# Four weight differences from VectorE to GpSimd, and one block's statistics ahead of a division

## The diff under test

The differences of experts 5 to 8 are computed by GpSimd, once the 18 routing steps of block 0 are done, and counted on a semaphore of their own (`w_late`), for which TensorE waits at these experts. VectorE's loop over them is gone. The statistics of block 1 stand ahead of the last attention division in place of behind it.

```diff
-    w_own = sem("wx_hi_of_vector")
+    w_own, w_late = sem("wx_hi_of_vector"), sem("wx_lo_of_gpsimd")
...
-    RG, NOWN = 2, 3
+    RG, NOWN, NLATE = 2, 3, 5
...
         scores_done(pool)
         pool.sem_inc(hl_done, R)
+        pool.wait_ge(route, NROUTE)
+        for e in range(NLATE, NE1):
+            pool.wait_ge(w_hi, e - NOWN + 1)
+            nc.gpsimd.tensor_tensor(wxl[:, e, :], wx[:, e, :], wxh[:, e, :], ALU.subtract).then_inc(w_late, 1)
         rstd_of(1)
         turns(pool, item)
...
         weights_lo(4)
+        norm_stats(1)
         divide_second()
-        norm_stats(1)
         weighted(0, 0)
         weighted(0, 1)
         residual_second()
         normalised(1)
-        for e in range(5, NE1):
-            weights_lo(e)
         turns(dve, item)
...
                 pe.wait_ge(gu_free, m + 1)
-                pe.wait_ge(w_lo, e + 1)
+                if e < NLATE:
+                    pe.wait_ge(w_lo, e + 1)
+                else:
+                    pe.wait_ge(w_late, e - NLATE + 1)
```

## What the kernel has to compute

```python
x = x + tanh(g_xattn) * attention(ctx, ctx, layernorm(x))     # 16 heads, 154 keys, relative bias, causal
h = layernorm(x)                                              # 4096 rows of 256
scores = sigmoid(h @ gate_w.T)                                # 8 experts; 2 of 4 groups, then 4 experts are chosen
cw = chosen scores / their sum * 2.5                          # (row, expert), 0 where not chosen
g, u = einsum('nh,ehi->eni', h, Wg), einsum('nh,ehi->eni', h, Wu)     # I = 128
routed = einsum('enh,ne->nh', einsum('eni,eih->enh', silu(g) * u, Wd), cw)
x = x + tanh(g_ffn) * (routed + silu(h @ Wg_s) * (h @ Wu_s) @ Wd_s)
```

## Baseline

| | |
|---|---|
| time, median of 3 runs | 638.78 us (636.84 to 639.2) |
| profiled execution | 637.0 us, span 635.2 us |
| granted TensorE clock, mean | 0.978 |
| busy: PE, PEld | 573.6 us (90%), 451.9 us (71%) |
| busy: DVE, ACT, POOL | 420.9 us (66%), 290.7 us (46%), 197.0 us (31%) |
| the chain that ended last | PE 74%, DVE 13%, issue 5%, ACT 3%, DMA 2% |
| POOL between 279.24 and 314.59 us | idle (35.35 us) |
| last routing step of block 0 on DVE | 303.01 to 303.23 us |
| xn, four normalisations of block 0 (from 279.74 us; POOL idle from 279.24 us) | 1.38 us |

### Profiler output for the unedited kernel

The page is one execution under the profiler, slowest core; times in us unless marked ns, Lnnn a source line. Parts: engine busy times, 40 slices in busy tenths (PEclk is TensorE's granted clock), DMA queues, the critical chain, the costliest instruction groups (busy, mean ns, idle before and its releaser), DMA issues.

```text
span 635.2 us, 10542 instructions
## 1 busy us (share of the span) xinstructions
PE 573.6 (90%) x3232; PEld 451.9 (71%) x3232; DVE 420.9 (66%) x884; ACT 290.7 (46%) x549; POOL 197.0 (31%) x199
## 2 busy tenths in 40 slices
PE   3647978899989999888989999999999999999997
PEld 3436745566557655544768888888888888888886
DVE  5396659875997688755777557466474754746454
ACT  3443578446855695477324342242423334233222
POOL 4155015500542045200123333224243242333223
PEclk9777999899999999999999999999999999999999
DMA  5883345435443535541510312203222032121320
GB/s 179 189 203 106 83 88 131 96 81 111 109 116 92 110 98 117 163 156 38 142 46 2 108 60 84 83 0 100 66 72 69 25 100 66 51 69 48 102 67 33
DMA packets 43585, 58.13 MB, mean 92 GB/s; under 512 B 8448, under 2 KB 25856, under 8 KB 43520
## 3 DMA queue, kind: packets, MB, share of 16 engines
q1 hardware_dynamic: 42464, 55.90, 32.4%
q10 hardware_dynamic: 1088, 1.84, 1.3%
HBM read 33.13 MB, written 6.11 MB: 62 GB/s over the span
## 4 chain that ended last, share of the span: by engine, by line
PE 74%; DVE 13%; issue 5%; ACT 3%; DMA 2%; SPq 1%; ACTq 1%; POOL 0%; DVEq 0%; POOLq 0%
PE py L1674 16%; PE pg L1658 16%; PE pu L1658 15%; PE smax L1010 4%; DVE mx L731 3%; PE oT L1077 3%; PE work L984 3%; PE work L1092 3%; PE oT L1081 3%; PE sT L1057 2%; DVE sx L746 2%; PE sT L1056 2%; PE pm L1628 1%; PE work L946 1%; PE pm L1620 1%
## 5 line engine op out<-in xcount | busy, mean ns | idle before, releaser
L1321 POOL TENSOR_TENSOR hl<-sg,hh 128x512 fp32r<-128x512 f32 x72 | 94.0, 1306 | 209.7 <-ACT hh L1366 209.7
L622 ACT ACTIVATE ex<-sT 128x512 f32<-128x512 f32 (+1 forms) x160 | 92.4, 593 | 75.1 <-PE sT L1057 53.3
L1360 ACT ACTIVATE sg<-pg 128x512 f32<-128x512 f32 x72 | 43.1, 598 | 181.6 <-PE pu L1658 181.5
L1674 PE MATMUL py<-split,hh 128*128 128x256 f32 x576 | 113.9, 282 | 0.1
L731 DVE TENSOR_REDUCE mx<-smax 128x2 f32<-128x308 f32 x187 | 81.1, 472 | 27.1 <-PE smax L1010 25.7
L1674 PEld LDWEIGHTS py<-split,hh 128*128 128x128 f32 x576 | 93.3, 189 | 3.9 <-issue 0.5
L1658 PE MATMUL pu<-x2h,split 128*128 128x512 f32 x288 | 90.5, 395 | 0.0
L1658 PE MATMUL pg<-x2h,split 128*128 128x512 f32 x288 | 90.3, 394 | 0.0
L1674 PE MATMUL py<-split,hl 128*128 128x256 f32 x288 | 80.6, 282 | 0.0
L1658 PEld LDWEIGHTS pu<-x2h,split 128*128 128x128 f32 x288 | 54.1, 188 | 13.0
L1500 DVE TENSOR_TENSOR sg<-cwb,sg 128x512 f32<-128x512 f32 x64 | 56.9, 891 | 8.9 <-DMA cwb<-cwt_d 6.3
(11 more groups left out here) (162 smaller groups left out, 953.1 us busy)
## 6 DMA issues: line engine op xcount, KB each, us to landing
cwb<-cwt_d SPq DMA_DIRECT2D x64, 256.0 KB, 3.4
qs<-qh SPq DMA_DIRECT2D x56, 128.0 KB, 2.5
ks<-km SPq DMA_DIRECT2D x16, 231.0 KB, 3.1
qs<-ql SPq DMA_DIRECT2D x28, 128.0 KB, 2.5
at<-rden_d SPq DMA_DIRECT2D x56, 64.0 KB, 2.3
out<-x SPq DMA_DIRECT2D x7, 512.0 KB, 4.5
wx<-in_wx SPq DMA_DIRECT2D x9, 384.0 KB, 7.4
x<-in_x SPq DMA_DIRECT2D x3, 1024.0 KB, 13.7
```

Source lines behind the costliest of these rows:

```text
L622: nc.scalar.activation(ex[:, g % 2, i % 5, q0:HALF], ST[i % 2][:, q0:HALF], ACT.Exp).then_inc(exp_s, 1)
L1321: nc.gpsimd.tensor_tensor(hl[:, i % R, :], sg[:, i % R, :], hh[:, i % R, :], ALU.subtract).then_inc(hl_done, 1)
L1360: nc.scalar.activation(sg[:, i % R, :], PG[i % RG][:], ACT.Silu).then_inc(sg_s, 1)
L1674: return nc.tensor.matmul(PY[j // 2][:, (j % 2) * D:(j % 2 + 1) * D], ha[:, i % R, j * P:(j + 1) * P], wa[:, e, 2 * C * I:XW], start=first ...
```

## Timing with the edit

| | before | after |
|---|---|---|
| time, median of 9 runs each | 639.16 us (636.3 to 640.19) | 635.8 us (634.69 to 637.7) |
| profiled execution, span | 635.2 us | 635.9 us |

A forecast was written before the change was run, and what follows sets the result against it. The prediction took TensorE to bound the kernel nearly everywhere (90% busy). Waits of 2.4 us at most, less 1.0 us of contention, gave 1.4 us gained: likeliest 637.5 us against 638.78, range 635.4 to 639.6.

The forecast's parts named there:

- The four differences leave the path: Second transposes of block 1: VectorE's four weight differences (3.55 us) no longer precede the remainder; TensorE's 1.93 us wait goes.
- The statistics help by what they do to GpSimd: Block 1's normalisations: GpSimd's hidden remainders come some 1.8 us earlier and end before them, saving 1.4 us of 2.77.
- Contention holds the division up: Last attention division: GpSimd and VectorE take turns, so it begins 0.5 to 2 us late; about 1 us taken.
- The sum: Turn from attention to experts: TensorE waits of 0.48 + 1.93 = 2.4 us at most, less 1.0 contention, 1.4 us gained.
- GpSimd's price: Four 128x768 differences on GpSimd take about 7.8 us, from 303.3 to roughly 311, long before expert 5 is needed.
- The strongest way to the other side: GpSimd's differences delay the reciprocals or stretch VectorE's operations; division 3 to 4 us late, gain lost, about 640 us.

## Afterwards

### Why the prediction was right in its direction and small in its size

The main cause of the measured gain: at the turn from attention to experts, two delays on VectorE's queue that TensorE stood behind are gone. The four weight differences (3.55 us) no longer stand ahead of the remainder that the second transposes of block 1 need, and with the statistics ahead of the division GpSimd's two hidden differences (`hl`) no longer run beside the four normalisations, which fell from 2.77 to 1.38 us. Against this, GpSimd's new work holds VectorE up by about 0.5 us. The trace prices all of it together at 2.14 us gained (21.64 to 19.50 us between the last routing step of block 0 and expert 4's first product), and everything behind is unchanged. The measured ratio gives 2.7 us, with 1.6 to 3.8 as its interval; the runs can't say whether anything was gained beyond the 2.14 us.

1. **The four differences leave the path: right.** Before, VectorE worked on them for 3.55 us ahead of the remainder on which the second transposes wait, and TensorE waited 1.93 us. After, that wait is 0.04 us and the second transposes follow the first by 2.06 us, the time that ScalarE's copy and VectorE's remainder need; TensorE's own products ahead of them end 0.04 us earlier. With only the differences moved the stretch shrank by 1.31 us, and the ratio of the times was 0.9967 (0.9941 to 0.9992).

2. **The statistics help by what they do to GpSimd: right, and shown alone.** The forecast said that putting them ahead of the division doesn't end the residual earlier, but lets GpSimd's two hidden differences finish before the four normalisations, which then take 1.4 us and not 2.77. With the statistics moved and all differences left on VectorE they took 1.37 us, and the stretch shrank by 1.17 us. With the order left as it was and the differences moved, they took 2.76 us, with GpSimd working from 317.97 to 320.55 beside them. (The forecast gave the statistics 1.82 us, from 312.59 to 314.43; that is 1.84 us.)

3. **Contention holds the division up: right in kind, mis-sized.** The forecast let the two engines take turns at VectorE's differences 3 and 4 and at the statistics, gave 0.5 to 2 us of delay at the division and took 1.0. The last output projection starts 0.75 us later. Difference 3 on VectorE took 1.93 us in place of 0.95: begun at 308.79, it ended 0.8 us behind the end of GpSimd's second difference at about 309.9, and GpSimd's third then took 2.58 us where the first had taken 1.82. So each waits for the whole instruction of the other. With the differences moved and the order left, the first half of the division was hit in the same way: 1.10 us in place of 0.69. The statistics, which the forecast had among those held up, weren't: they read one tensor and ran in 1.39 us against 1.40, and two products of VectorE that take one operand from PSUM ran beside GpSimd in 1.29 us, as before. With GpSimd's differences left out the stretch was 18.98 us: contention costs 0.52 us. The projection was 0.22 us late even then, as the division waited for its DMA, 3.94 us in place of 3.77; what lengthens the DMA isn't shown. The Trainium skill, SBUF — State Buffer, section "Who interferes with whom", says of two such instructions: the port pair that VectorE and GpSimd share is an exclusive lock, and a VectorE instruction with two SBUF inputs contends with a GpSimd instruction that reads SBUF, while one with at most one SBUF input outside the two-port modes doesn't. The trace agrees with that rule in each of the cases above. The section also has `tensor_scalar` among those that can contend, which the normalisations' 2.77 and 1.37 us bear out.

4. **The sum: two terms were mis-sized, both to the same side.** The gain was summed from TensorE's idle times ahead of the first and the second transposes, 0.48 + 1.93 = 2.4 us, "at most". The second held; the first was mis-sized. Cut by starts it is 0.24 (projection to down product) + 0.73 (to the first transposes) + 1.92 (to the second) = 2.89 us: TensorE's idle rows leave out that a product behind a wait can't overlap with the one ahead of it (322.70 starts before the products ahead of it end at 322.86, where before 0.48 us lay between), and that the down product of expert 0 starts sooner behind the projection (4.95 us and not 5.19). The loss was taken as 1.0 us and was 0.75. Net 2.14 us by the trace and not 1.4, and the forecast 637.5 us (638.78 - 1.4 is 637.4) is 1.7 us over the measured median of 635.8, inside its range. The trace accounts for 0.7 us of that; where the rest lies isn't shown.

5. **GpSimd's price.** Four differences were put at 7.8 us from a product of the same kind (1.30 us for 512 columns). They took 8.66 us, of which the first, undisturbed, 1.82; four of that are 7.3 us, the rest is waiting for VectorE. Expert 5's ended at 308.12, and even expert 4's first product begins only at 325.36. The Trainium skill, GPSIMD Engine Reference, section "Elementwise — side-by-side cycle accounting", has a float32 `tensor_tensor` of 2048 columns take 1.96 times as long on GpSimd as on VectorE. The trace agrees for these 768 columns: 1.82 / 0.95 = 1.9.

The strongest way to the other side, 3 to 4 us of delay at the division, didn't come: the division started 0.78 us later, 9.15 us after the routing step against 8.37. GpSimd started at 306.30, while VectorE's reciprocals ran, and these, begun at 306.11, took the 0.55 us that they took before.

### What to carry to other kernels

Work moved from VectorE to GpSimd isn't free even where GpSimd idles: here VectorE's differences and its division (two SBUF inputs) and its normalisations were held up by GpSimd's instructions (1.93 us in place of 0.95, 1.10 in place of 0.69, 2.77 in place of 1.37), while its operations with a PSUM operand and its statistics did not. So put GpSimd's work beside the latter. The reverse is a gain: look for VectorE operations that take twice their usual time, and see whether a small reordering moves GpSimd's instructions off them. When a change touches one stage, compare the stretch between two landmarks of the trace around it; the spans of two profiles can differ more than the change is worth.

### What the runs showed that was not expected

The head of the program, up to the last routing step of block 0, took 301.91, 302.78, 303.01, 303.86 and 305.86 us in the five profiled executions, with the same instructions, while the tail of 310.5 us agreed to 0.04 us. The profile of the kernel after has the longest head, and so a span 0.7 us longer than before although its stretch is 2.14 us shorter. The whole of this spread is there by the first output projection, which starts at 108.67, 109.41, 111.07, 111.77 and 113.64 us, in the same order. The granted clock was 0.66 to 0.69 between 40 and 60 us in all five, but between 60 and 80 us it was 1.00 in the two with the shortest heads and 0.91 in the other three; from 325 us to 560 us it was 1.00 both before and after. What makes the head vary wasn't tried, and whether the clock is cause or consequence isn't shown; nor is it whether a part of the measured 2.7 us lies there.

The two halves of the change don't add up: 1.17 and 1.31 us alone, 2.14 together. Cut by starts on TensorE, they overlap at the second transposes. The statistics alone already gain 0.44 us there (3.54 us from the first to the second transposes in place of 3.98), because the shorter normalisations let the differences on VectorE begin sooner; the differences alone gain 1.89 us (2.09), and both together only 1.92. The delay of the projection, on the other hand, nearly adds up: 0.22 and 0.59 us alone, 0.75 together. With both, the division starts 9.15 us after the routing step and not 8.55 as with the differences alone, as the statistics stand ahead of it; but it then takes 1.26 us and not 1.71, because GpSimd's last difference is over.
